# First weights of the expert part and first blocks of memory attention loaded in the part in front, and the last cross-attention rows copied back apart

## What was changed

Cross-attention issues the loads of the first two cd weight blocks into two buffers of their own, `w_ahead`, while it finishes its last batch, and fetches the output rows of batches 12 to 14 in one transfer and those of batch 15 in another (before: 12 to 15 in one). The expert part takes its first two blocks from `w_ahead`, so its own ring of loads starts with the third. A tile `lend` holds the nine small work buffers of the expert part; once the last expert output has been added, the context blocks and context rows of batches 0 and 1 are loaded into it, while the mq products still run. Memory attention uses `lend` for its raw and row buffers in all batches, and its own loads begin with batch 2. In its ScalarE program the load of the rows moves out of `exp`.

```diff
--- before.py
+++ after.py
@@ -127,12 +127,19 @@
                     end_stage()
                 dense_chain(nc, sem, sbuf, d, big, q_rows, q_parts, hT, is_v, con, wcol, flag, ps, ones)
                 end_stage()
-            cross_attention(nc, sem, sbuf, d, big, q_parts, cctx, ps, con, ident)
+            w_ahead = [sbuf(st, f"w_ahead{i}", [P, 2 * P]) for i in range(2)]
+            w_came = [nc.alloc_semaphore(name=f"w_came{i}") for i in range(2)]
+            cross_attention(nc, sem, sbuf, d, big, q_parts, cctx, ps, con, ident, w_ahead, w_came)
             end_stage()
-            g_parts = mlp_chain(nc, sem, sbuf, d, hT, is_v, con, wcol, flag, big, ps, ones)
+            lend = sbuf(st, "lend", [P, 9 * G])
+            half = 2 * (M + 1)
+            ahead = ([lend[:, i * half:(i + 1) * half].rearrange("p (k m) -> p k m", k=2) for i in range(2)],
+                     [lend[0:MK, 2 * half + i * MT * CC:2 * half + (i + 1) * MT * CC].rearrange("p (k c) -> p k c", k=MT) for i in range(2)],
+                     [nc.alloc_semaphore(name=f"ctx_ahead{i}") for i in range(2)], [nc.alloc_semaphore(name=f"mem_ahead{i}") for i in range(2)])
+            g_parts = mlp_chain(nc, sem, sbuf, d, hT, is_v, con, wcol, flag, big, ps, ones, lend, ahead, w_ahead, w_came)
             end_stage()
             am = sbuf(st, "am", [P, 2, B, S])
-            memory_attention(nc, sem, sbuf, d, g_parts, am, bank, con, ident)
+            memory_attention(nc, sem, sbuf, d, g_parts, am, ahead, bank, con, ident)
             end_stage()
             tail_chain(nc, sem, sbuf, d, big, am, hT, con, wcol, ps, ones, out)
 
@@ -692,7 +699,7 @@
                         store((s - 5) // 2)
 
 
-def cross_attention(nc, sem, sbuf, d, big, q_parts, cctx, ps, con, ident):
+def cross_attention(nc, sem, sbuf, d, big, q_parts, cctx, ps, con, ident, w_ahead, w_came):
 
     MP = M + 1
     NP = NH // 2
@@ -807,10 +814,10 @@
                         to = od[:, e, b, :].rearrange("(q pp d) s -> pp d q s", pp=2, d=CHD)[pp]
                         sp.dma_start(to, nrm[b % 2][2 * CHD * j:2 * CHD * j + CHD].rearrange("d (q s) -> d q s", q=NQ)).then_inc(o_written[b % 2], 16)
 
-                def fetch_rows(c):
-                    for r in range(2):
-                        sp.wait_ge(o_written[r], 64 * (2 * c + 2))
-                    sp.dma_start(cctx[:, :, 4 * c:4 * c + 4, :], od[:, :, 4 * c:4 * c + 4, :]).then_inc(back, 16)
+                def fetch_rows(b0, b1):
+                    for b in range(max(b0, b1 - 2), b1):
+                        sp.wait_ge(o_written[b % 2], 64 * (b // 2 + 1))
+                    sp.dma_start(cctx[:, :, b0:b1, :], od[:, :, b0:b1, :]).then_inc(back, 16)
 
                 sp.dma_start(w_kv[:, :, :], d["w_ckv"]).then_inc(w_loaded, 16)
                 load_context(0)
@@ -836,9 +843,15 @@
                         write_queries({-1: 2, 3: 3, 7: 4}[b])
                     if phase == 1 and 0 <= b - 1 < B:
                         write_rows(b - 1)
-                        if b % 4 == 0:
-                            fetch_rows(b // 4 - 1)
-                sp.wait_ge(back, 16 * (B // 4))
+                        if b % 4 == 0 and b < B:
+                            fetch_rows(b - 4, b)
+                        if b == B - 1:
+                            fetch_rows(B - 4, B - 1)
+                            for i in range(2):
+                                sp.dma_start(w_ahead[i][:, :], d["w_cd"][i]).then_inc(w_came[i], 16)
+                        if b == B:
+                            fetch_rows(B - 1, B)
+                sp.wait_ge(back, 16 * (B // 4 + 1))
 
             @block.gpsimd
             def _(pool):
@@ -1084,7 +1097,7 @@
                         invert(b - 1)
 
 
-def mlp_chain(nc, sem, sbuf, d, hT, is_v, con, wcol, flag, big, ps, ones):
+def mlp_chain(nc, sem, sbuf, d, hT, is_v, con, wcol, flag, big, ps, ones, lend, ahead, w_ahead, w_came):
 
     RB = 8 * P
     CUT = 6
@@ -1097,8 +1110,9 @@
         language = sem("language")
         raw, whi, wlo = many(2, "raw", [P, RB]), many(3, "whi", [P, RB], F32R), many(3, "wlo", [P, RB], F32R)
         x = sbuf(st, "x", [P, 4, KT * 2 * G], F32R)
-        tmp, prod, gate = many(3, "tmp", [P, G]), many(2, "prod", [P, G]), many(2, "gate", [P, G])
-        rstd, sq, total = many(2, "rstd", [P, G]), many(2, "sq", [P, G]), many(2, "total", [P, G])
+        lent = [lend[:, i * G:i * G + G] for i in range(9)]
+        tmp, gate, sq, prod = lent[0:3], lent[3:5], lent[5:7], lent[7:9]
+        rstd, total = many(2, "rstd", [P, G]), many(2, "total", [P, G])
 
         cctx = big[:, 0, 0:4 * N].rearrange("p (k t b s) -> p k t b s", k=2, t=2, b=B)[:, :, 0, :, :].bitcast(F32)
         c_hi, c_lo = (big[:, 1, i * 2 * N:(i + 1) * 2 * N].rearrange("p (k n) -> p k n", k=2) for i in range(2))
@@ -1118,6 +1132,10 @@
         def by_pool(j):
 
             return ring[j][3] == 1
+
+        def unsplit(j):
+
+            return w_ahead[j] if j < 2 else raw[j % 2]
 
         def lows(j):
 
@@ -1224,11 +1242,17 @@
             @block.sync
             def _(sp):
                 for j, r in enumerate(ring):
-                    if j >= 2:
+                    if j < 2:
+                        continue
+                    if j >= 4:
                         sp.wait_ge(w_low_p if by_pool(j - 2) else w_low_v, lows(j - 2))
                     sp.dma_start(raw[j % 2][:, 0:r[5]], r[4]).then_inc(w_loaded[j % 2], 16)
+                sp.wait_ge(added, residual_done("down", 1, 2 * KT - 1, NG - 1))
                 for i in range(2):
-                    sp.wait_ge(w_loaded[i], 16 * ((len(ring) + 1 - i) // 2))
+                    sp.dma_start(ahead[0][i][:, :, :], d["ctx_t"][i]).then_inc(ahead[2][i], 16)
+                    sp.dma_start(ahead[1][i][:, :, :], d["ctx_rows"][i]).then_inc(ahead[3][i], 16)
+                for i in range(2):
+                    sp.wait_ge(w_loaded[i], 16 * ((len(ring) - 1 - i) // 2))
 
             @block.tensor
             def _(pe):
@@ -1335,10 +1359,13 @@
                     if j >= len(ring):
                         return
                     R = ring[j][5]
-                    act.wait_ge(w_loaded[j % 2], 16 * (j // 2 + 1))
+                    if j < 2:
+                        act.wait_ge(w_came[j], 16)
+                    else:
+                        act.wait_ge(w_loaded[j % 2], 16 * (j // 2))
                     if j >= 3:
                         act.wait_ge(*block_done(j - 3))
-                    act.activation(whi[j % 3][:, 0:R], raw[j % 2][:, 0:R], ACT.Copy).then_inc(w_high, 1)
+                    act.activation(whi[j % 3][:, 0:R], unsplit(j)[:, 0:R], ACT.Copy).then_inc(w_high, 1)
 
                 def round_high(q):
                     k, h, a, kt = q
@@ -1426,7 +1453,7 @@
                         return
                     R = ring[j][5]
                     pool.wait_ge(w_high, j + 1)
-                    pool.tensor_tensor(wlo[j % 3][:, 0:R], raw[j % 2][:, 0:R], whi[j % 3][:, 0:R].bitcast(F32), ALU.subtract).then_inc(w_low_p, 1)
+                    pool.tensor_tensor(wlo[j % 3][:, 0:R], unsplit(j)[:, 0:R], whi[j % 3][:, 0:R].bitcast(F32), ALU.subtract).then_inc(w_low_p, 1)
 
                 def round_low(q):
                     n = number[q]
@@ -1482,7 +1509,7 @@
                         return
                     R = ring[j][5]
                     dve.wait_ge(w_high, j + 1)
-                    dve.tensor_tensor(wlo[j % 3][:, 0:R], raw[j % 2][:, 0:R], whi[j % 3][:, 0:R].bitcast(F32), ALU.subtract).then_inc(w_low_v, 1)
+                    dve.tensor_tensor(wlo[j % 3][:, 0:R], unsplit(j)[:, 0:R], whi[j % 3][:, 0:R].bitcast(F32), ALU.subtract).then_inc(w_low_v, 1)
 
                 def round_low(q):
                     n = number[q]
@@ -1904,7 +1931,7 @@
                 open_query(3)
 
 
-def memory_attention(nc, sem, sbuf, d, g_parts, am, bank, con, ident):
+def memory_attention(nc, sem, sbuf, d, g_parts, am, ahead, bank, con, ident):
 
 
 
@@ -1914,20 +1941,19 @@
         def two(name, shape, dt=F32):
             return [sbuf(st, f"{name}{i}", shape, dt) for i in range(2)]
 
-        raw, hi, lo = two("raw", [P, 2, MP]), two("hi", [P, 2, MP], F32R), two("lo", [P, 2, MP], F32R)
-        mem = two("mem", [MK, MT, CC])
+        raw, mem, loaded, mem_loaded = ahead
+        hi, lo = two("hi", [P, 2, MP], F32R), two("lo", [P, 2, MP], F32R)
         g = two("g", [P, 2, 2, S], F32R)
         neg_max, probs, probs_t = two("neg_max", [S, 1]), two("probs", [S, M]), two("probs_t", [MK, MT * S])
         den, rden, rows = two("den", [S, 1]), two("rden", [S, 1]), two("rows", [S, CC])
         sc, pt, ob, xb = bank[0:2], bank[2:4], bank[4:6], bank[6]
-        loaded, mem_loaded = [sem("loaded"), sem("loaded")], [sem("mem_loaded"), sem("mem_loaded")]
         high, low, g_ready, scored, maxed, exped, turned, copied, weighted, inverted, normed, rows_turned, stored, passed = (
```

(15 more changed lines are left out.)

## What the kernel has to compute

```python
ctx = sdpa(q, k, v, causal=True)                       # self-attention, 16 heads
h = h + where(vm, ctx @ v_dense, ctx @ l_dense)
cctx = sdpa(heads(rms(h) @ cq_w), ck, cv)              # cross-attention, 361 context rows
h = h + cctx @ cdense_w                                # "cd" in the kernel
mi = rms(h)
h = h + where(vm, silu(mi@v_gate)*(mi@v_up)@v_down, silu(mi@l_gate)*(mi@l_up)@l_down)   # "gu", "down"
memory_proj = memory @ W_mem.T                         # folded: the query goes through W_mem ("mq")
attn = softmax(h @ memory_proj.T / sqrt(512))
memory_context = attn @ memory_proj
h = h + sigmoid([h, memory_context] @ W_gate + b) * memory_context
out = rms(h)
```

## The kernel as it stood

| | |
|---|---|
| time, median of 3 runs | 1366.01 us (1363.18 to 1408.45) |
| profiled execution's own time | 1376.81 us |
| its span, mean granted TensorE clock | 1374.9 us, 0.912 |
| PE busy | 1170.3 us (85%) |
| PEld busy | 1063.1 us (77%) |
| DVE busy | 841.9 us (61%) |
| ACT busy | 626.1 us (46%) |
| POOL busy | 505.6 us (37%) |
| mean DMA rate | 95 GB/s |
| matmul of cd and down on a high part (L1253, ps<-big,whi), x504 | mean 352 ns |

### Profiler output for the unedited kernel

How to read it: one execution, slowest core, us unless ns; L and a number is a source line. 1 busy time by engine, 2 the same in 40 slices (tenths; PEclk the granted TensorE clock), 3 DMA queues, 4 the chain that set the end, 5 groups by cost and what they waited for, 6 DMA issues and landing times. The chain is left out here.

```text
span 1374.9 us, 22527 instructions
## 1 busy us (share of the span) xinstructions
PE 1170.3 (85%) x8336; PEld 1063.1 (77%) x8336; DVE 841.9 (61%) x1127; ACT 626.1 (46%) x1412; POOL 505.6 (37%) x547
## 2 busy tenths in 40 slices
PE   5989989979947888888757799999999997665995
PEld 4889967768836777777646799989999997554994
DVE  8797657779653666666647766875333433445664
ACT  4331149955424666665434444343333223333653
POOL 6557425555243333431013445533333411321011
PEclk9999979989967999999757899999999998688998
DMA  5222100010069688885112243233222221442101
GB/s 197 85 93 70 62 1 3 2 63 16 0 152 243 182 185 232 201 222 159 23 46 80 62 123 112 90 108 89 81 77 60 74 68 47 131 126 90 31 25 72
DMA packets 68992, 130.06 MB, mean 95 GB/s; under 512 B 22936, under 2 KB 41468, under 8 KB 67340
## 3 DMA queue, kind: packets, MB, share of 16 engines
q1 hardware_dynamic: 66764, 122.50, 31.6%
q10 hardware_dynamic: 2112, 5.95, 1.5%
HBM read 100.80 MB, written 27.62 MB: 93 GB/s over the span
## 5 line engine op out<-in xcount | busy, mean ns | idle before, releaser
L1253 PE MATMUL ps<-x,whi 128*128 128x400 f32 x944 | 255.9, 351 | 16.7 <-DVE wlo L1485 9.4
L1253 PEld LDWEIGHTS ps<-x,whi 128*128 128x128 f32 x944 | 178.8, 192 | 19.0 <-DVE wlo L1485 10.0
L1485 DVE TENSOR_TENSOR wlo<-raw,whi 128x1024 fp32r<-128x1024 f32 (+3 forms) x66 | 84.1, 1275 | 171.1 <-ACT whi L1341 171.0
L1043 DVE TENSOR_REDUCE neg_max<-ps 100x2 f32<-100x722 f32 x128 | 116.3, 909 | 112.7 <-PE ps L914 112.5
L1253 PE MATMUL ps<-x,wlo 128*128 128x400 f32 x472 | 164.8, 349 | 0.0
L278 PE MATMUL ps<-big 128*128 128x400 f32 x720 | 143.3, 357 | 22.6 <-DVE big L477 14.1
L1253 PE MATMUL ps<-big,whi 128*128 128x400 f32 x504 | 138.6, 352 | 18.9 <-POOL big L1437 16.8
L278 PEld LDWEIGHTS ps<-big 128*128 128x128 f32 x720 | 134.3, 195 | 24.2 <-issue 14.1
L1341 ACT ACTIVATE whi<-raw 128x1024 fp32r<-128x1024 f32 (+3 forms) x82 | 74.3, 907 | 149.3 <-PE ps L1253 121.3
L1253 PEld LDWEIGHTS ps<-big,whi 128*128 128x128 f32 x504 | 94.9, 191 | 22.0 <-issue 17.2
L995 ACT ACTIVATE probs_t<-ps 121x1200 f32<-121x1200 f32 x64 | 75.0, 1173 | 45.4 <-PE ps L936 44.3
(11 more groups left out here) (223 smaller groups left out, 2680.3 us busy)
## 6 DMA issues: line engine op xcount, KB each, us to landing
raw<-in_w_gu SPq DMA_DIRECT2D x44, 512.0 KB, 3.5
big<-cross_k SPq DMA_DIRECT2D x16, 1086.0 KB, 7.5
raw<-in_w_qkv SPq DMA_DIRECT2D x48, 256.0 KB, 2.7
cross_k<-k_hi SPq DMA_DIRECT2D x32, 362.0 KB, 5.3
raw<-in_w_down SPq DMA_DIRECT2D x16, 384.0 KB, 3.1
mem<-in_ctx_rows ACTq DMA_DIRECT2D x16, 363.0 KB
ctx_raw<-in_ctx_t SPq DMA_DIRECT2D x16, 362.0 KB, 6.0
cross_k<-k_lo SPq DMA_DIRECT2D x16, 362.0 KB, 5.5
```

What stands on the lines that cost most here:

```text
L1043: dve.tensor_reduce(neg_max[m % 2][:, 2 * pp:2 * pp + 2], sc[0:S, :, 0:M], AX_X, ALU.max, negate=True).then_inc(maxed, 1)
L1253: ins = pe.matmul(acc, w[j % 3][:, c:c + P], v[:, kt, cols], start=start and kt == kts[0] and n == 0, stop=stop and kt == kts[-1] and n == ...
L1485: dve.tensor_tensor(wlo[j % 3][:, 0:R], raw[j % 2][:, 0:R], whi[j % 3][:, 0:R].bitcast(F32), ALU.subtract).then_inc(w_low_v, 1)
```

## Forecast, written ahead of the run

The prediction took TensorE to bound the kernel inside its stages, with a chain of transfer, ScalarE, GpSimd and TensorE at the seams; 1.8 + 1.7 + 2.6 = 6.1 us, from 1366.0 to about 1360 us, range 1354 to 1365.

## Measured

The kernel now needs 0.8% less time.

The changed kernel is faster: the ratio to the kernel before is 0.992, with a 95% interval of 0.9895 to 0.9944. On the 1366.0 us of before that is 10.9 us less (7.6 to 14.3), about 1355 us. Of the kernel before 36 executions were timed, the fastest at 1363.18 us, and of the changed one 36, the fastest at 1355.94 us. In the executions compared the median is 1373.05 us before and 1362.33 us after, so the 1366.0 us, a median of three, lies at the low end.

A forecast was written before the change was run, and what follows sets the result against it.

The forecast's parts named there:

- two seams between stages: Cross-attention to expert part, and expert part to memory attention, where TensorE stands idle; 6.1 us saved in all.
- The copy of the last rows: Between cross-attention's last copy of rows and the expert part's first load: 4.4 us, of which about 1.8 us go.
- the first seam: From cross-attention's last rows to the expert part's first matmul; 1.8 us for the copy and 1.7 us for weights go.
- The first weights: Behind the barrier ahead of the expert part, ScalarE waits 2.1 us for its first weights; 1.7 us go.
- The context blocks: Ahead of memory attention, first context load to ScalarE's first split: 3.1 us, of which about 2.6 us go.
- the inner periods of both stages stay as they are: Inside the expert part and memory attention, behind the seams, nothing changes; no gain counted there.
- the second seam: From the first context load to ScalarE's first split, ahead of memory attention; about 2.6 us of 3.1 go.
- The way to the other side: Earlier start lengthens the low-clock stretches behind idle time by 20 us, losing some 10 us: about 1370 us; no chance given.

The follow-up runs named there:

- the second half: Only the `lend` tile with the early load of context blocks and rows, against the kernel before; one comparable execution, 1375.45 us, too few for a ratio.

## Afterwards

### Why the prediction was wrong

The prediction was 1360 us, by 6.1 us taken off two seams between stages. The measured gain is 10.9 us (7.6 to 14.3). The direction and the seams were right; what lies between them was not. That the changed kernel's own executions have a median of 1362.3 us, near the 1360, is luck in part: the sum set out from 1366.0 us, where the kernel before has 1373.05 us in the executions compared, and the 4.8 us by which the gain was put too small offset part of these 7.0.

The seams. Their sum was forecast at 6.1 us and is 5.9 in the traces, with each term a little off. The copy of the last rows was taken at 1.8 us; with that copy made apart and nothing else changed, the first seam shrank from 12.8 to 11.7 us, so it is 1.1. A quarter of the bytes still takes 3.5 us from issue to the next stage's first load, against 4.4 for all of them: the 1.7 us in which a 25 KB store lands was not the price of this transfer and the barrier behind it. The first weights were taken at 1.7 us; loaded early with nothing else changed they cut the seam by 1.9. The context blocks were taken at 2.6 us and brought 2.9 (7.7 to 4.8 us), and with their load put back behind the barrier in the changed kernel the seam was 7.4 us again.

The step that failed is the sentence that the inner periods of both stages stay as they are. The expert part, with the same 2228 matmul records, went from 443.8 to 439.3 us, and it took 439.1 us with the first seam's change alone, 439.6 us with the context loads put back, and 443.6 us with the second seam's change alone. In the traces it thus goes with the first seam's change, and it has two parts:

- A wait that the early weights also removed. ScalarE's fourth split of a weight block waited 3.3 us for its load, until 8.3 us behind the stage's first matmul, because the first two blocks sat in the two raw buffers in front of it. With those two blocks in buffers of their own it starts at 6.7 us, and the chain of roundings behind it moves along. TensorE's first and its longest wait in the first gate products, before and after the change:

```profile
734.41 0.67 PE L1253 MATMUL ps<-x,whi 128*128 128x400 f32 x1 [2.10 <-DVE wlo L1485]
...
745.40 0.70 PE L1253 MATMUL ps<-x,whi 128*128 128x400 f32 x1 [5.32 <-POOL x L1437]
```

```profile
732.25 0.42 PE L1277 MATMUL ps<-x,whi 128*128 128x400 f32 x1 [1.00 <-DVE wlo L1512]
...
743.21 0.70 PE L1277 MATMUL ps<-x,whi 128*128 128x400 f32 x1 [5.31 <-POOL x L1464]
```

  The longest wait ends 33.3 us behind the stage's first matmul (712.11) before and 31.7 us (711.50) after. It ends at 31.7 to 31.8 us in all four traces with the early weights and at 33.2 to 33.3 us in three without them, so these 1.6 us are shown. (With the matmuls added ahead of it, the stage began at the high clock, and the wait ended at 31.1 us.) The late load was there to be read in the timeline of before.
- TensorE's clock, the 2.9 us that are left. In the 20 us that hold the end of the first gate products, the granted clock was 0.57 before and 0.74 after, and TensorE got through 31 matmuls before and 42 after:

```profile
732.10:752.10 20.00, 10.62 (x31) 8.68 (x29) 12.18 (x18) 6.83 (x12) 7.37 (x6) 0.57 0.18 54
```

```profile
731.50:751.50 20.00, 10.99 (x42) 9.53 (x43) 12.51 (x18) 8.71 (x14) 7.35 (x6) 0.74 0.21 57
```

The first is of the kernel before, the second of the changed one. The levels are 1.2 and 2.4 GHz; in both kernels TensorE waits some microseconds for operands at this point, and the clock falls in the wait and comes back sooner or later behind it. With batch 15's rows copied apart and nothing else changed this part was 3.1 us, with the weights alone 0.4.

The main cause of the measured gain, as far as it is shown, is thus the waits that the change removed: 3.0 us at the first seam, 2.9 at the second, and 1.6 in the expert part, 7.5 us of the 10.9. The prediction had the two seams and put the third at nothing. The sum lies just below the interval of 7.6 to 14.3 us. The rest, some 3.4 us as a difference, would be TensorE's clock; the pair of traces has 2.9 us of it in the expert part, which would make 10.4 us, but that this clock gain comes with the change is argued from one trace of each kernel and not shown. The whole times neither bear it out nor rule it out: with the first seam's change alone the ratio was 0.9982 (0.9934 to 1.003), 2.5 us less, and at most 9.0 less, where its trace has 7.7 us less in the seam and the expert part. That trace is of its fastest execution, 1358.79 us; the other three compared took 1371.64 to 1373.3 us.

Memory attention. The pair of traces shows 8.3 us less there, which cannot be credited to the change from this pair: with that stage's own code and buffers unchanged it took 80.6, 87.2, 90.1, 90.5 and 93.9 us in five traces, and with the changed ones 83.9, 85.6 and 89.6. In all eight its length follows its granted clock, from 80.6 us at 0.97 to 93.9 us at 0.80, and the new layout makes no difference at a like clock (89.6 us with it and 90.1 and 90.5 without it, all at 0.85). Between its batches TensorE waits 1.0 to 2.6 us for VectorE, and the clock falls in some of these waits and not in others.

The way to the other side that the prediction named, a clock that stays low longer after an earlier start, did not come about: the first 10 us of the expert part had a granted clock of 0.74 before and 0.78 after. The Trainium skill, in "TensorE: Matmul & The Clock Gate", Part 1 (The HAM clock gate), says that the activity window which sets the clock runs free of the kernel, so that one kernel shows different patterns from run to run. Memory attention is in keeping with it, 80.6 to 93.9 us for the same code of that stage, though each of these is one trace of another kernel. The expert part agrees less well: three traces with the first seam's change agree within 0.5 us at 439.1 to 439.6 us, and two without it at 443.6 and 443.8.

What stays open: whether the clock's 2.9 us in the expert part follow from the change or fell that way in three traces of three. Memory attention leaves a like question, since its three shortest traces are those with the whole first seam changed. So does the second half's layout: with it and the first seam's change, the context blocks loaded late, three executions took 1359.75 to 1362.22 us, and with the first seam's change alone three of four took over 1371. No run here separates a rule from a draw.

### What to carry to other kernels

When a load is moved ahead of a stage, look past the stage's first instruction: in a ring of buffers the blocks behind the moved ones also start sooner, and the next wait that names a transfer in the timeline is part of the price. When two traces differ by more than the waits that were removed, set the stages side by side with their granted clocks before crediting the change; here a stage differed by 13 us between kernels in which its code was the same. Set the traced execution's own time beside the others of its kernel, too: one traced execution here was some 13 us shorter than the three other executions compared. Here a copy cut to a quarter of its bytes took 3.5 us instead of 4.4, so price such a copy by the nearest row of a whole transfer up to its follower, not by its bytes.

### What the runs showed of the hardware

- Keeping TensorE busy through a wait raised the clock (0.35 us instead of 0.67 for the first matmul), but in memory attention the clock was back at 0.50 within 12 us, and nothing was gained.
- An idle time of 2.35 us ahead of the same four matmuls was followed by the low clock in some kernels (2.70 and 2.91 us) and by the high one in others (1.89 and 1.90 us, after 2.34 us).
- 400 KB and 100 KB copied back from DRAM took 4.4 and 3.5 us from issue to the next stage's first load, the barrier included.
- At granted clocks of 0.80 to 0.97, the same 272 matmuls between waits of 1.0 to 2.6 us made a stage of 93.9 to 80.6 us.
